# Attention with the score banks dealt anew: one maximum per unit over two banks, P times V in blocks of two units

**Profile.** How to read it: one execution, slowest core, us unless ns; L and a number is a source line. 1 busy time by engine, 2 the same in 40 slices (tenths; PEclk the granted TensorE clock), 3 DMA queues, 4 the chain that set the end, 5 groups by cost and what they waited for, 6 DMA issues and landing times.

```text
span 171.6 us, 3688 instructions
## 1 busy us (share of the span) xinstructions
PE 150.7 (88%) x1312; PEld 76.3 (44%) x1312; DVE 141.4 (82%) x236; ACT 133.4 (78%) x249; POOL 83.4 (49%) x135
## 2 busy tenths in 40 slices
PE   7878769979979899899979899888789999998992
PEld 7654235523433344333323333332225876785870
DVE  8776997776989999977999887994653999968992
ACT  8489873795879799977999978999779774797640
POOL 8339948246528344554437541226200474536660
PEclk9999995796999999999999999999999999999999
DMA  4867461527302263722022021030120210010103
GB/s 113 188 251 223 131 184 36 155 72 209 102 0 69 65 173 112 209 74 63 0 69 63 6 75 49 8 101 27 63 61 0 83 43 2 0 61 0 61 4 122
DMA packets 15336, 14.28 MB, mean 83 GB/s; under 512 B 2718, under 2 KB 14422, under 8 KB 15318
## 3 DMA queue, kind: packets, MB, share of 16 engines
q1 hardware_dynamic: 13910, 13.12, 25.5%
q0 software_dynamic: 1408, 0.93, 2.1%
HBM read 4.34 MB, written 3.15 MB: 44 GB/s over the span
## 4 chain that ended last, share of the span: by engine, by line
PE 43%; DVE 17%; ACT 15%; issue 12%; POOL 6%; DMA 5%; SPq 0%; DVEq 0%; POOLq 0%; ACTq 0%
PE bank L722 11%; ACT p_exp L1016 11%; PE bank L635 8%; DVE neg_max L1165 7%; POOL gated_lo L538 5%; PE bank L701 5%; DMA q_stack<-max_rows 4%; PE bank L607 2%; PE bank L593 2%; PE bank L666 2%; PE bank L675 2%; PE bank L772 2%; PE bank L582 1%; DVE k_stack L1075 1%; PE bank L773 1%
## 5 line engine op out<-in xcount | busy, mean ns | idle before, releaser
L1165 DVE TENSOR_REDUCE neg_max<-bank 128x2 f32<-128x512 f32 x128 | 81.7, 686 | 10.3 <-PE bank L635 9.7
L1016 ACT ACTIVATE p_exp<-bank 128x512 f32<-128x512 f32 x128 | 69.2, 594 | 11.9 <-PE bank L701 10.9
L722 PE MATMUL bank<-p_exp,v_all 128*25 128x256 f32 x512 | 41.2, 396 | 0.5
L635 PE MATMUL bank<-k_stack,q_stack 62*128 62x256 bf16 x256 | 26.2, 282 | 7.1 <-DVE neg_max L1165 4.7
L538 POOL TENSOR_TENSOR gated_lo<-rs,gated_hi 128x512 fp32r<-128x512 f32 x14 | 18.4, 1312 | 26.4 <-ACT gated_hi L1045 25.0
L701 PE MATMUL bank<-q_stack,k_stack 64*128 64x256 bf16 x256 | 25.4, 273 | 5.4 <-ACT p_exp L1016 4.4
L515 POOL DMA_DIRECT2D q_stack<-max_rows x32 | 17.7, 555 | 20.5 <-ACT max_rows L965 15.7
L635 PEld LDWEIGHTS bank<-k_stack,q_stack 62*128 62x128 bf16 x256 | 8.4, 95 | 33.9 <-DVE neg_max L1165 29.4
L701 PEld LDWEIGHTS bank<-q_stack,k_stack 64*128 64x128 bf16 x256 | 11.3, 96 | 13.8 <-ACT p_exp L1016 7.8
L722 PEld LDWEIGHTS bank<-p_exp,v_all 128*25 128x25 f32 x512 | 9.5, 102 | 15.8 <-issue 8.1
L499 POOL CAST max_parts<-neg_max 128x16 bf16<-128x16 f32 x16 | 3.1, 196 | 26.2 <-DVE neg_max L1165 26.2
(11 more groups left out here) (116 smaller groups left out, 223.3 us busy)
## 6 DMA issues: line engine op xcount, KB each, us to landing
q_stack<-parts SPq DMA_DIRECT2D x18, 128.0 KB
k_stack<-parts SPq DMA_DIRECT2D x18, 128.0 KB
o_rows<-o_sb SPq DMA_DIRECT2D x8, 256.0 KB, 2.1
o_den<-o_rows SPq DMA_DIRECT2D x8, 128.0 KB, 3.2
o_num<-o_rows SPq DMA_DIRECT2D x8, 128.0 KB, 3.1
out_t<-o_num SPq DMA_DIRECT2D x8, 128.0 KB, 1.9
back<-back_w SPq DMA_DIRECT2D x1, 832.0 KB, 9.0
x_sb<-x_t SPq DMA_DIRECT2D x3, 256.0 KB, 7.0
```

The lines of the kernel that those rows point to most:

```text
L635: mm = nc.tensor.matmul(scores[r][:, t * N:(t + 1) * N], q_stack[rows, c % STACKS, g, at + t * 128:at + (t + 1) * 128], k_stack[rows, c % ...
L722: mm = nc.tensor.matmul(bank[32 * j:32 * j + V_WINDOW, 6 + b % 2, half * N:(half + 1) * N], v_all[:, b, t, :, :].rearrange("p h w -> p (h ...
L1016: nc.scalar.activation(p_exp[:, u % 4, par, :, :], bank[:, RING + v % RING, :].rearrange("p (t q) -> p t q", t=KT), ACT.Exp, scale=D ** -0 ...
L1165: nc.vector.tensor_reduce(out=neg_max[:, k % 2, :, par, g], in_=bank[:, n % RING, :].rearrange("p (t k) -> p t k", t=KT), axis=AX.X, op=AL ...
```

**Starting point.**

- time, median of 3 (lowest, highest): 171.65 us (170.91, 171.7)
- span of the profiled execution: 171.6 us
- TensorE matmul busy: 150.7 us (88%)
- VectorE busy: 141.4 us (82%)
- ScalarE busy: 133.4 us (78%)
- GpSimd busy: 83.4 us (49%)

**Computes.**

```python
# x [8,256,128], cond [8,128], mask [8,256]; 16 heads of 8; all float32
def adaln(x, c):
    sc = silu(c)
    shift = sc @ shift_w.T + shift_b
    scale = clip(sc @ scale_w.T + scale_b + 1.0, 0.1, 10.0)
    norm = max(l2norm(x) * 128 ** -0.5, 1e-6)
    return x / norm * norm_w * scale[:, None] + shift[:, None]
def attention(h, mask):
    q, k, v = heads(h @ qkv_w.T)
    a = where(mask == 0, -inf, q @ k.T * 8 ** -0.5)   # a row that is all -inf becomes 0
    return (softmax(a) @ v) @ proj_w.T + proj_b
def mlp(h):
    x1, x2 = split(h @ w1.T + b1)                     # 512 + 512
    return silu(x1) * x2 @ w2.T + b2
x = x + attention(adaln(x, c), mask)
x = x + mlp(adaln(x, c))
```

**Change tried.** The eight banks of PSUM are dealt anew. The query scores have two slots of two banks each (banks 0 to 3); one maximum operation reads both banks of a unit. The transposed scores have a ring of three banks (4 to 6), and through it pass the turned maxima, all but the first, and the mean squares of the first two chunks. Bank 7 alone takes P times V, and is emptied by ScalarE before the next batch. P times V is issued for two units at once, after every odd unit's transposed scores, three units behind. The lead of the query scores over the transposed ones goes from 8 to 10 units, and the maxima are turned two units later. The reading semaphores follow the rings.

```diff
-LEAD = 8
+LEAD = 10
 
 
 
 P_LN_SUM, P_INVERSE_SUM, P_OVER_SUM, P_PROJECT, P_SQUARE, P_MEAN, P_LN_NORM, P_INVERSE_NORM, P_NORM, P_SHIFT, \
     P_SECOND_PART = (7, 8, 9, 11, 12, 14, 14, 15, 17, 19, 22)
-RING = 3
-RING_TURNS = 2
-LAG = 2
+QUERY_SLOTS = 2
+KEY_RING = 3
+KEY_BANKS = 4
+PV_BANK = 7
+TURN_BANK = 4
+LAG = 3
...
-    return 4 * k + 4
+    return 4 * k + 6
...
-def ring_items():
+def query_items():
     items = []
     for p in range(UNITS + LEAD):
         if p < UNITS:
-            items += [("scores", p, 0), ("scores", p, 1)]
-        items += [("turn", k) for k in range(RING_TURNS) if turn_position(k) == p]
+            items.append(("scores", p))
         items += [("project", c) for c in range(NC - 1) if project_position(c) == p]
         items += [("square", c) for c in range(EARLY, NC - 1) if square_position(c) == p]
     return items
 
 
-ITEMS = ring_items()
+def key_items():
+    items = []
+    for p in range(LEAD, UNITS + LEAD):
+        items += [("turn", k) for k in range(1, HALVES) if turn_position(k) == p]
+        items += [("scores", p - LEAD, r) for r in range(2)]
+        items += [("square", c) for c in range(EARLY) if square_position(c) == p]
+    return items
+
+
+ITEMS = query_items()
+KEY_ITEMS = key_items()
...
+def key_bank(n):
+
+    return KEY_BANKS + n % KEY_RING
...
-            def ring_bank(n):
-
-                if n >= RING:
-                    pe.wait_ge(s_ad, drained(n - RING))
-                return bank[:, n % RING, :]
+            def query_slot(n):
+
+                if n >= QUERY_SLOTS:
+                    pe.wait_ge(s_ad, drained(n - QUERY_SLOTS))
+                first = 2 * (n % QUERY_SLOTS)
+                return bank[:, first:first + 2, :]
+
+            def key_slot(n):
+
+                if n >= KEY_RING:
+                    pe.wait_ge(s_key_read, drained(n - KEY_RING))
+                return bank[:, key_bank(n), :]
...
-                scores = [ring_bank(item("scores", u, r)) for r in range(2)]
+                if u == 1:
+                    pe.wait_ge(s_inv, 5)
+                scores = query_slot(item("scores", u))
                 for t in range(KT):
                     for r in range(2):
                         rows = slice(r * HEAD_ROWS, r * HEAD_ROWS + ROW_MAX)
-                        mm = nc.tensor.matmul(scores[r][:, t * N:(t + 1) * N],
+                        mm = nc.tensor.matmul(scores[:, r, t * N:(t + 1) * N],
                                               q_stack[rows, c % STACKS, g, at + t * 128:at + (t + 1) * 128],
                                               k_stack[rows, c % STACKS, g, at:at + N], start=True, stop=True,
                                               tile_position=(r * HEAD_ROWS, 0))
-                        if t == KT - 1:
-                            mm.then_inc(s_a, 1)
+                mm.then_inc(s_a, 1)
...
-                if k < RING_TURNS:
-                    turned, done = ring_bank(item("turn", k)), s_a
+                if k == 0:
+                    pe.wait_ge(s_inv, 7)
+                    turned, done = bank[:, TURN_BANK, :], s_turn
                 else:
-                    turned, done = bank[:, turn_bank(k), :], s_turn
-                    if k % 2 == 0 and k >= 4:
-                        pe.wait_ge(s_od, k // 2 - 1)
-                    if k % 2:
-                        pe.wait_ge(s_turned, k - RING_TURNS)
-                    for c in range(EARLY):
-                        if k == 4 * (c + 1) + 5:
-                            pe.wait_ge(s_inv2, 2 * c + 1)
+                    if k == 1:
+                        pe.wait_ge(s_turned, 1)
+                    turned, done = key_slot(key_item("turn", k)), s_key
...
             def mean_square_2(c):
                 if c < EARLY:
-                    squares, done = bank[:, square_bank(c), :], s_squares
-                    pe.wait_ge(s_turned, 4 * (c + 1) + 4 - RING_TURNS + 1)
+                    squares, done = key_slot(key_item("square", c)), s_key
                 else:
-                    squares, done = ring_bank(item("square", c)), s_a
+                    squares, done = query_slot(item("square", c))[:, 0, :], s_a
                 pe.wait_ge(s_sq2, c + 1)
...
-                for i in range(2):
-                    nc.tensor.matmul(bank[:, 6 + i, :], zero_row[:, :], ones_row[:, :], start=True, stop=True)
+                nc.tensor.matmul(bank[:, PV_BANK, :], zero_row[:, :], ones_row[:, :], start=True, stop=True)
...
             def key_scores(u):
                 b, g = divmod(u, G)
                 c, at = b // BC, (b % BC) * N
-                v = 2 * u
                 if u % 4 == 0:
                     k = u // 4
                     pe.wait_ge(s_mr[k % 2], 32 * (k // 2 + 1))
                 if u == 0:
-                    pe.wait_ge(s_inv, 2 * NP)
-                if u == 1:
                     pe.wait_ge(s_v_out, NC)
-                if v + 1 >= RING:
-                    pe.wait_ge(s_e, v + 1 - RING + 1)
+                    pe.wait_ge(s_rest[1], NP)
+                scores = [key_slot(key_item("scores", u, r)) for r in range(2)]
                 for t in range(KT):
                     for r in range(2):
                         rows = slice(r * HEAD_ROWS, (r + 1) * HEAD_ROWS)
-                        mm = nc.tensor.matmul(bank[:, RING + (v + r) % RING, t * N:(t + 1) * N],
+                        mm = nc.tensor.matmul(scores[r][:, t * N:(t + 1) * N],
                                               k_stack[rows, c % STACKS, g, at + t * 128:at + (t + 1) * 128],
                                               q_stack[rows, c % STACKS, g, at:at + N], start=True, stop=True,
                                               tile_position=(r * HEAD_ROWS, 0))
                         if t == KT - 1:
-                            mm.then_inc(s_b, 1)
+                            mm.then_inc(s_key, 1)
...
             def p_times_v(q, t):
 
                 b, quad = divmod(q, 4)
                 side, half = divmod(quad, 2)
                 if t == 0:
-                    pe.wait_ge(s_e, 4 * q + 4)
+                    pe.wait_ge(s_key_read, drained(key_item("scores", 2 * q + 1, 1)))
                     if q == 0:
                         pe.wait_ge(s_const, 9)
                     if quad == 0 and b % BC == 0:
                         pe.wait_ge(s_zeros, b // BC + 1)
                     if quad == 0 and b >= 1:
-                        pe.wait_ge(s_turned, 2 * b + 1 - RING_TURNS + 1)
+                        pe.wait_ge(s_od, b)
                 for j in range(4):
                     first = (4 * quad + j) * V_WINDOW - side * V_AT
-                    mm = nc.tensor.matmul(bank[32 * j:32 * j + V_WINDOW, 6 + b % 2, half * N:(half + 1) * N],
+                    mm = nc.tensor.matmul(bank[32 * j:32 * j + V_WINDOW, PV_BANK, half * N:(half + 1) * N],
...
             for p in range(UNITS + LEAD):
                 u = p - LEAD
+                for k in range(HALVES):
+                    if p == turn_position(k):
+                        turn_maxima(k)
                 if p < UNITS:
                     query_scores(p)
                 if u >= 0:
@@ -819,21 +838,19 @@
                         key(e)
                     if p == PRE_V[e - 1]:
                         values(e - 1)
-                if u == LAG:
+                if u == LAG - 1:
                     zero_outputs()
-                if u >= LAG:
-                    p_times_v((u - LAG) // 2, (u - LAG) % 2)
-                if p % 4 == 0 and 4 <= p <= UNITS:
-                    turn_maxima(p // 4 - 1)
+                if u >= LAG and u % 2:
+                    for t in range(KT):
+                        p_times_v((u - LAG) // 2, t)
                 for c in range(NC - 1):
                     if p == project_position(c):
                         project(c)
                     if p == square_position(c):
                         mean_square_2(c)
             mlp_in(0)
-            for u in range(UNITS - LAG, UNITS):
-                p_times_v(u // 2, u % 2)
-
+            for t in range(KT):
+                p_times_v(UNITS // 2 - 1, t)
...
             def turned(k):
-                act.wait_ge(s_turn, k - RING_TURNS + 1)
-                act.wait_ge(s_mr[k % 2], 32 * (k // 2))
-                nc.scalar.activation(max_rows[:, k % 2, :], bank[0:2 * G, turn_bank(k), 0:2 * 64].bitcast(BF16),
-                                     ACT.Copy).then_inc(s_turned, 1)
+                n = key_item("turn", k)
+                act.wait_ge(s_key, written(n))
+                if k >= 2:
+                    act.wait_ge(s_mr[k % 2], 32 * (k // 2))
+                nc.scalar.activation(max_rows[:, k % 2, :], bank[0:2 * G, key_bank(n), 0:2 * 64].bitcast(BF16),
+                                     ACT.Copy).then_inc(s_key_read, 1)
...
             for u in range(UNITS):
+                for k in range(1, HALVES):
+                    if u == turn_position(k) - LEAD:
+                        turned(k)
```

(102 more changed lines are left out.)

**Outcome.** The kernel now needs 2.7% more time.

The changed kernel took 175.62 us (median of 4 runs, 174.84 to 176.43) against 171.68 us of the kernel before, run beside it (170.91 to 171.83). The ratio is 1.0271, with a 95% interval of 1.0214 to 1.0327: slower, near the predicted 174.5 us and inside the range.

What follows compares the result with a forecast made beforehand. It took three nearly level engines as the bound, with TensorE's pairs slowed by waiting for exponentials: 171.65 + 8 (slower pairs) - 5 (ScalarE's extras swallowed) = 174.6 us. It predicted 174.5 us, range 167.5 to 179 us.

Steps and rivals of the forecast that it cites:

- The prediction's mechanism: TensorE's loop: the block leaves one interval of a pair only query scores while transposed scores wait; 1.39 against 1.26 us a unit.
- A pair takes 1.14 + 0.32 + 1.1 + 0.22 = 2.78 us: TensorE, per pair: wait between transposed scores, on to P times V, its block, on to transposed scores; 1.39 us a unit.
- The wait comes from three banks for the transposed scores: Transposed scores need two of three banks, so wait for the previous unit's first exponential; 1.14 us apart where that was the wait.
- The single maximum operation saves 0.1 us a unit where VectorE sets the pace: VectorE's maxima: one fixed cost goes, 0.1 us per unit, 6 us in all, useful only where VectorE sets the pace.
- Plus 8 us over 64 units, 5 us given back: All units: slower pairs add 8 us; ScalarE idling 0.6 us per pair swallows many of its extras, giving back 5 us.
- The 1.26 us of a clean unit: TensorE's time per unit before the change: 0.22 us to transposed scores, 0.32 us to P times V, 0.72 us to query scores.
- The start moves by under 1 us: Kernel start, where the first transposed scores wait for the last piece's rest: should move by under 1 us.
- the forecast of +2.9 us: Whole kernel: 171.65 + 8 - 5 = 174.6 us, stated as 174.5 us; slower by over 0.5% given 0.60.
- The strongest way to a faster kernel: Query banks and lead decouple VectorE from TensorE; ScalarE sets the pace, 0.07 us a unit lower, 167 us; faster 0.30.

Runs made afterwards that it cites:

- the second traces of the two kernels: Kernel before and changed kernel, both unchanged, each traced once more: 171.46 us and 173.47 us, one execution each.

**Why the prediction was right, and where its sum was only lucky.**

The changed kernel took 175.62 us, the prediction said 174.5 us. **The main cause** is how the banks and the block fall together: P times V, issued for two units at once, leaves one interval of each pair without work for TensorE while it waits for the exponential to free a bank of the transposed scores' ring of three. In the changed kernel a plain pair of units took 2.77 us where it had taken 2.50 us, and TensorE's idle time before transposed scores was 20.5 us, 18.8 us of it for an exponential, against 5.4 us before. With the block of P times V alone put into the kernel before, the time rose by 1.0% (ratio 1.0104, 1.0056 to 1.0152), and units 8 to 63 took 84.0 us, against 82.4 us without and 84.2 us in the whole change.

The block is enough by itself, but it is not the only part that is. Units 8 to 57, numbered from 0, took 72.9 us in the kernel before, 75.7 us in the kernel before with blocks, 75.8 us in the changed kernel, and 75.7 us again in the changed kernel without blocks. There the rest of the change cost what the block cost. The waits in its rows, from 50 to 110 us, are 3.4 us before transposed scores, for an exponential, where turned maxima have taken one of the three banks, and 2.9 us for the emptying of the single bank of P times V. So taking the block out of the changed kernel left 174.74 us (ratio 1.0206) and did not bring the old time back. The costs lie over each other and don't add.

The prediction's mechanism was right for the kernel as it stands, and its steps measured as follows.

- *A pair takes 1.14 + 0.32 + 1.1 + 0.22 = 2.78 us.* The trace has 1.22 + 0.32 + 1.00 + 0.23 = 2.77 us for a plain pair. Each term is within 0.1 us, and the two that are off cancel. An engine that works in order can be costed this way from three kinds of rows: the distance of two issues, the row that names the releaser, and the transition from one kind of matmul to the next.
- *The wait comes from three banks for the transposed scores.* Right for the changed kernel, too narrow as a rule. With three banks for the query scores and blocks kept, a fourth bank for the transposed scores took units 8 to 63 from 85.6 to 83.8 us. It left no wait before transposed scores from 50 to 110 us (11.3 us in the changed kernel), but 12.7 us of waiting for VectorE before the query scores came in its place, and the time stayed at 175.7 us. With the block alone, two rings of three banks, the wait also stood on VectorE's side (8.5 us).
- *The single maximum operation saves 0.1 us a unit where VectorE sets the pace.* Right: the row fell from 81.7 to 75.7 us, 0.09 us a unit, and it set no pace in the units. With two maximum operations in the changed kernel the time was 175.24 us and units 8 to 63 took the same 84.2 us.
- *Plus 8 us over 64 units, 5 us given back.* Both terms were too large, and that their difference came near is luck. The 1.26 us of a clean unit were taken for the pace of the kernel before, which spends 82.4 / 56 = 1.47 us a unit from the ninth on; only its plain pairs run at 2.50 us. Pairs with a turn of the maxima, an emptying of P times V's bank or a projection took 2.6 to 3.5 us already, and there the block's wait lies over theirs. ScalarE idles 0.47 us in a plain pair, not 0.6 us. Counted over pairs, units 8 to 57 lost 2.9 us and the last six won 1.1 us. There the projection and the second norm's matmul fell elsewhere between the exponentials: ScalarE's two waits, 1.01 and 0.95 us in the first trace of the kernel before, became none and 0.25 us. That is +1.8 us. The first eight units won 0.3 us and 0.5 us more lie behind the last exponential, 2.0 us in all between the second traces of the two kernels.
- *The start moves by under 1 us.* Right for like traces: the first exponential began at 34.6 us in the second trace of each. But ScalarE stood idle for 1.75 us before it in the changed kernel, and not before: VectorE did the maxima of ten units and the last piece's rest first. In the changed kernel's first trace the exponential began at 35.8 us, with the granted clock at 0.50 from 7.8 to 11.2 us.
- *Not in the sum:* turned maxima in the ring of three and one bank for P times V. Without blocks they cost 0.38 us for each turn and 0.31 us for each batch; under the block they are nearly hidden.

What stays open: the second traces differ by 2.0 us (171.7 and 169.6 us), the medians by 3.9 us, so the other 1.9 us have no shown cause, and that the forecast of +2.9 us came within 1.1 us of the median is in part luck. The first trace of the changed kernel is 1.2 us late at the start, with the lower clock early on. Its four timed executions show a mean granted clock of 0.98, its second trace 0.99; whether the changed kernel meets the lower clock more often than the kernel before was not shown. The lead of ten units was in every variant of the changed kernel and was not run by itself, nor were the mean squares in the transposed scores' ring.

The strongest way to a faster kernel, that ScalarE alone would set the pace, did not come about: ScalarE was busy 57.86 us of the 66 us from 50 to 116 us, less than the 59.29 us before.

**What to carry to other kernels.**

Count for each in-order producer how long it is away in one piece, and whether every consumer has a filled buffer for that long; a piece twice as long that was given one more bank on one side waited on the other (12.7 us for VectorE in the place of 11.3 us for ScalarE). That banks on both sides would have paid was not run. A faster operation on an engine with near-level neighbours is worth what their loop allows, here nothing in the units. Before a cause is called the only one, take it out of the changed kernel too: here the block cost 2.8 us in units 8 to 57 when put in alone, and taking it out gave nothing back. Take the pace of the kernel before from the whole stretch, pair by pair, and not from its cleanest unit.

**What the runs showed of the hardware that was not expected.**

A single stretch at the lower clock (granted 0.50) went with a first exponential 1.2 us later when it fell into the start: 35.8 against 34.6 us in the changed kernel, and 37.2 against 36.0 us in two variants without blocks that differ in the use of one bank. It went with up to 2.7 us more when it fell into the units: 12.5 us for units 24 to 29 without blocks and with four banks for the transposed scores, against 9.8 us in the changed kernel without blocks. The rings differ as well, and with a bank of their own for the turned maxima the same units took 10.7 us with no such stretch, so how much of the 2.7 us is the clock's is not shown. Sixteen matmuls of P times V issued in one piece took 1.06 us, eight took 0.63 us, so the second eight add only 0.43 us. To the next query scores it was 1.00 us from the start of sixteen, and 0.72 us from the start of eight, or 1.44 us for two times eight: the block does save TensorE 0.44 us a pair, and the wait takes more than that.
